# Attention loops on another table of PSUM banks: three for scores, one for values

**Profiler page.** One profiled execution on the slowest core, in us unless ns is written; L12 is line 12 of the kernel. 1 busy time (PEld: TensorE's weight loads), 2 busy tenths in 40 slices (PEclk: granted clock), 3 DMA queues, 4 the chain that ended last, 5 costly groups with the idle time before them and its releaser, 6 DMA issues.

```text
span 3638.8 us, 62854 instructions; the slowest of 8 cores (3605.5 to 3638.8 us)
## 1 busy us (share of the span) xinstructions
PE 3108.8 (85%) x18848; PEld 1479.3 (41%) x18848; DVE 2225.7 (61%) x3192; ACT 1730.9 (48%) x3038; POOL 450.7 (12%) x413
## 2 busy tenths in 40 slices
PE   4888877786889899996878888898887898989998
PEld 2334444444334344443324444444454343434443
DVE  3575676775568464632687767767764367665642
ACT  3667554456345243321226667656775244342421
POOL 0211598890000000000000000000000000000000
PEclk9977797876999999997978979878998999999999
DMA  7555455565444544546000000000111444454545
GB/s 192 188 167 158 127 186 172 173 188 192 159 145 158 173 167 174 180 151 191 7 7 1 7 7 7 2 7 1 25 59 67 148 134 163 144 182 149 191 146 179
DMA packets 121821, 443.40 MB, mean 122 GB/s; under 512 B 15264, under 2 KB 15520, under 8 KB 121120
## 3 DMA queue, kind: packets, MB, share of 16 engines
q1 hardware_dynamic: 81808, 292.57, 23.4%
q0 software_dynamic: 39696, 146.82, 13.7%
HBM read 395.16 MB, written 58.72 MB: 125 GB/s over the span
## 4 chain that ended last, share of the span: by engine, by line
PE 57%; DVE 14%; issue 11%; ACT 7%; DMA 6%; POOL 2%; SPq 1%; DVEq 1%; ACTq 0%; POOLq 0%
PE PA L530 9%; PE PB L721 7%; PE PA L477 7%; PE PA L721 6%; PE PA L762 6%; PE PB L762 6%; PE PB L502 5%; PE PA L553 4%; DVE mx L1197 4%; ACT E L956 3%; PE PB L470 2%; ACT sil L1001 2%; PE PB L594 2%; DMA WGU<-wgu_t 1%; POOL w L1502 1%
## 5 line engine op out<-in xcount | busy, mean ns | idle before, releaser
L956 ACT ACTIVATE E<-PA 128x512 bf16<-128x512 f32 (+3 forms) x1664 | 912.3, 571 | 503.4 <-PE PA L553 268.6
L1197 DVE TENSOR_REDUCE mx<-PB 128x2 f32<-128x1024 f32 (+3 forms) x780 | 886.2, 1158 | 251.5 <-PE PB L502 197.6
L553 PEld LDWEIGHTS PA<-Vp,E 128*128 128x128 bf16 x6272 | 444.5, 108 | 332.8 <-issue 196.7
L553 PE MATMUL PA<-Vp,E 128*128 128x65 bf16 x6272 | 519.0, 208 | 39.0 <-DVE QB L1172 18.6
L721 PE MATMUL PB<-xT,WGU 128*128 128x512 bf16 x2048 | 460.9, 386 | 35.3 <-DVE tgb L1421 21.4
L530 PE MATMUL PA<-QA,KA 65*128 65x512 bf16 (+1 forms) x832 | 383.5, 464 | 74.0 <-ACT E L956 68.6
L477 PE MATMUL PA<-actT,WQK 128*128 128x512 bf16 x1024 | 376.5, 436 | 32.1 <-DVE KB L1172 12.2
L530 PE MATMUL PA<-QB,KB 128*128 128x512 bf16 (+1 forms) x832 | 323.0, 391 | 77.9 <-ACT E L956 72.0
L502 PE MATMUL PB<-KA,QA 64*128 64x512 bf16 (+3 forms) x780 | 329.8, 423 | 32.4 <-DVE mx L1197 30.6
L502 PE MATMUL PB<-KB,QB 64*128 64x512 bf16 (+3 forms) x780 | 331.6, 425 | 0.0
L721 PEld LDWEIGHTS PB<-xT,WGU 128*128 128x128 bf16 x2048 | 200.9, 99 | 293.2 <-issue 69.1
(11 more groups left out here) (167 smaller groups left out, 3325.0 us busy)
## 6 DMA issues: line engine op xcount, KB each, us to landing
WGU<-wgu_t SPq DMA_DIRECT2D x254, 512.0 KB, 3.5
WD<-wd_t SPq DMA_DIRECT2D x128, 512.0 KB, 3.5
win<-wg POOLq DMA_DIRECT2D x64, 512.0 KB, 4.7
win<-wu POOLq DMA_DIRECT2D x64, 512.0 KB, 4.7
win<-wd POOLq DMA_DIRECT2D x64, 512.0 KB, 4.3
X<-x SPq DMA_DIRECT2D x8, 2048.0 KB, 11.8
wgu_t<-wtr POOLq DMA_DIRECT2D x64, 256.0 KB, 2.7
wd_t<-wtr POOLq DMA_DIRECT2D x32, 256.0 KB, 2.6
```

The lines of the kernel that those rows point to most:

```text
L553: mm = pe.matmul(OB[group % 2][:, j * 128:j * 128 + 65], E[t % 4][:, j * 128:(j + 1) * 128], V4[:, kt, 2 * c + hl, 0:65], start=(kt == 0 a ...
L956: act.activation(E[t % 4][:, c0:512], SB[t % 2][:, c0:512], AF.Exp, scale=0.125).then_inc(S["exp"], 1)
L1197: dve.tensor_reduce(mx4[:, qt, :, ch], ps[:, :, 0:w], AXX, ALU.max).then_inc(S["aread"], 1)
```

**Starting point.**

| | before |
|---|---|
| median of three runs | 3665.29 us (3648.7 to 3851.69) |
| profiled execution, its time | 3640.52 us |
| its span, slowest core | 3638.8 us |
| busy: TensorE, VectorE, ScalarE, GpSimd | 3108.8, 2225.7, 1730.9, 450.7 us |
| mean granted TensorE clock, by core | 0.895 to 0.906 |
| exponentials (L956) | first at 195.8 us, last at 2849.1 us |

**Task.**

```python
# x: [8, 2048, 1024] f32; 16 heads of 64
x = x + attn_a(layernorm(x))     # causal, no output projection
x = x + ffn(layernorm(x))
x = x + attn_b(layernorm(x))     # not causal, with w_proj and b_proj
x = x + ffn(layernorm(x))
# attention: q = q / 8; softmax(q k^T) v per head
# ffn: silu(bitlinear(x, w_gate)) * bitlinear(x, w_up), then bitlinear(., w_down), inner 4096,
#   bitlinear: activations rounded to 8 bit by token, weights to -1, 0, 1 by the mean of |w|
```

**Change tried.** Scores get three banks and values one. A table made on the host (banks) says for every tile which bank its score goes to and when it may be issued; the same three banks are lent to the projections and to the turned blocks. Value matmuls come one to three tiles late, at most two tiles' worth in one slot (v_due), and the two slots after the last of a group have none. There are six E tiles. Each projection is evicted half by ScalarE and half by VectorE. Maxima are spread over all but six tiles of a pair, and two projection matmuls fill a tile without maxima. Weights of two pairs are loaded at other pieces.

```diff
@@ -125,38 +125,92 @@
 def a_due(causal):
-    nb, na = len(b_tiles(causal)), len(a_slots(causal))
-    due = [[] for _ in range(nb)]
-    for i in range(na - 1):
-        due[i * (nb - 12) // (na - 1)].append(i)
-    due[nb - 6].append(na - 1)
+    nb, slots = len(b_tiles(causal)), a_slots(causal)
+    nreal = sum(qt >= 0 for qt, _ in slots)
+    due, j = [[] for _ in range(nb)], 0
+    for i, (qt, _) in enumerate(slots[:-1]):
+        if qt >= 0:
+            due[j * (nb - 6) // nreal].append(i)
+            j += 1
+        else:
+            due[(j - 1) * (nb - 6) // nreal + 1].append(i)
+    due[nb - 2].append(len(slots) - 1)
     return due
 def p_due(causal):
+    nb, adue = len(b_tiles(causal)), a_due(causal)
+    mm, ev = [[] for _ in range(nb)], [[] for _ in range(nb)]
+    for k in range(8):
+        i, ic = (10 * k + 1, 0) if causal else (16 * k + 6, 0)
+        while ic < NIC:
+            if not adue[i]:
+                mm[i].append((k, ic, 2))
+                ic += 2
+                last = i
+            i += 1
+        ev[last + 1].append(k)
+    return mm, ev
+def v_due(causal):
     nb = len(b_tiles(causal))
-    mm, ev = [[] for _ in range(nb)], [[] for _ in range(nb)]
-    if not causal:
-        for k in range(8):
-            for ic in range(NIC):
-                mm[16 * k + 6 + ic].append((k, ic, 1))
-            for h in range(2):
-                ev[16 * k + 14 + h].append((k, h))
-        return mm, ev
-    for hl in range(2):
-        w2, w3 = 40 * hl + 12, 40 * hl + 24
-        for i in range(4):
-            mm[w2 + 6 + i].append((4 * hl, 2 * i, 2))
-        for h in range(2):
-            ev[w2 + 10 + h].append((4 * hl, h))
-        for j in range(3):
-            for i in range(2):
-                mm[w3 + 5 + 4 * j + i].append((4 * hl + 1 + j, 4 * i, 4))
-            for h in range(2):
-                ev[w3 + ((7, 8), (11, 12), (15, 15))[j][h]].append((4 * hl + 1 + j, h))
-    return mm, ev
+    kts = [kt for c in range(NPAIR) for _, _, kt in (b_tiles(causal) if c + 1 < NPAIR else last_tiles(causal))]
+    nt, at = len(kts), 0
+    due, ends = [[] for _ in range(nt + 8)], []
+    for t, kt in enumerate(kts):
+        if kt == 0 and t:
+            ends.append(at)
+            at += 3
+        at = max(at, t + 1)
+        while len(due[at]) == 2:
+            at += 1
+        due[at].append(t)
+    ends.append(at)
+    return due, ends
+def banks(causal):
+    nb = len(b_tiles(causal))
+    nt = NPAIR * nb
+    mm, ev = p_due(causal)
+    _, ends = v_due(causal)
+    free, back = [(0, None), (1, None), (2, None)], [[] for _ in range(nt + 16)]
+    when, of, was, u = [[] for _ in range(nt)], {}, {}, 0
+    turned = {}
+    for g, e in enumerate(ends):
+        if not causal and block_done(g) is not None and e + 3 < nt:
+            turned[e + 3] = g
+    while u < 3:
+        b, _ = free.pop(0)
+        of[u], was[u] = b, None
+        u += 1
+    for t in range(nt):
+        free.append((of[t], t))
+        free += back[t]
+        c, i = divmod(t, nb)
+        if t in turned:
+            key = (turned[t],)
+            of[key], was[key] = free.pop(0)
+            back[t + 3].append((of[key], key))
+        if c + 2 < NPAIR:
+            for k, ic0, _ in mm[i]:
+                if ic0 == 0:
+                    key = (c + 2, k)
+                    of[key], was[key] = free.pop(0)
+            for k in ev[i]:
+                back[t + 2].append((of[(c + 2, k)], (c + 2, k)))
+        while free and u < nt:
+            of[u], was[u] = free.pop(0)
+            when[t].append(u)
+            u += 1
+    return when, of, was, turned
...
+    E = [sb("E%d" % i, [128, 512], BF16) for i in range(6)]
     rec = sb("rec", [128, 8], F32)
     w16b = sb("w16b", [128, D], I16)
...
@@ -310,7 +364,8 @@
     PA = nc.alloc_psum_tensor("PA", [128, 2048], F32)
     PB = nc.alloc_psum_tensor("PB", [128, 2048], F32)
-    SB = (PA[:, 0:512], PA[:, 512:1024])
+    SB = (PA[:, 0:512], PA[:, 512:1024], PA[:, 1024:1536])
+    OV = PA[:, 1536:2048]
     OB = (PA[:, 1024:1536], PA[:, 1536:2048])
     AB = (PB[:, 0:1024].rearrange("p (h k) -> p h k", h=2),
           PB[:, 1024:2048].rearrange("p (h k) -> p h k", h=2))
...
             def taken(b):
-                pe.wait_ge(S["qkA" if b % 2 == 0 else "qkD"], 2 * (b // 2 + 1))
+                pe.wait_ge(S["qkA"], b + 1)
+                pe.wait_ge(S["qkD"], b + 1)
...
@@ -520,49 +577,54 @@
                     if t == 0:
                         pe.wait_ge(S["aread"], n.now("slot"))
+                        taken(burst0 + 15)
                     if kt == 0:
                         pe.wait_ge(S["qm%d" % qb], 32 * (rep + c + 1))
-                    if t >= 2:
-                        pe.wait_ge(S["exp"], exp0 + t - 1)
+                    vacated(t)
                     q, k = QK[c % 3][hl], QK[c % 3][2 + hl]
                     edge = causal and kt >= 4 * qb
                     rows = 65 if hl == 0 else 128
-                    mm = pe.matmul(SB[t % 2][:, c0:512], k[0:rows, kt * 128:(kt + 1) * 128],
+                    to = SB[bank_of[t]]
+                    mm = pe.matmul(to[:, c0:512], k[0:rows, kt * 128:(kt + 1) * 128],
                                    q[0:rows, qb * 512 + c0:qb * 512 + 512],
                                    start=True, stop=not edge, skip_group_check=True)
                     if edge:
-                        mm = pe.matmul(SB[t % 2][:, c0:c0 + 128], ident[:, :], diagk[:, :],
+                        mm = pe.matmul(to[:, c0:c0 + 128], ident[:, :], diagk[:, :],
                                        start=False, stop=True, skip_group_check=True)
                     mm.then_inc(S["sB"], 1)
-                def value(t, group):
+                def vacated(key):
+                    last = held_by[key]
+                    if isinstance(last, int):
+                        pe.wait_ge(S["exp"], exp0 + last + 1)
+                    elif last is not None and len(last) == 2:
+                        taken(burst0 + 8 * last[0] + last[1])
+                    elif last is not None:
+                        pe.wait_ge(S["trc"], trc0 + turned_blocks.index(last[0]) + 1)
+                def value(t):
                     c, i = divmod(t, nb)
                     hl, qb, kt = (tiles if c + 1 < NPAIR else ends)[i]
                     c0 = first_col(qb, kt)
                     pe.wait_ge(S["exp"], exp0 + t + 1)
                     if kt == 0:
-                        if group >= 2:
-                            pe.wait_ge(S["norm"], norm0 + group - 1)
-                        taken(n.now("burst") - 1)
-                        if group < 2:
-                            taken(n.now("burst") - 2)
-                        if not causal and group >= 2 and block_done(group - 2):
-                            pe.wait_ge(S["trc"], n.now("trp"))
+                        pe.wait_ge(S["norm"], norm0 + n.now("group"))
+                        n.up("group")
                     last = kt == (4 * qb + 3 if causal else NTT - 1)
                     for j in range(c0 // 128, 4):
-                        mm = pe.matmul(OB[group % 2][:, j * 128:j * 128 + 65], E[t % 4][:, j * 128:(j + 1) * 128],
+                        mm = pe.matmul(OV[:, j * 128:j * 128 + 65], E[t % 6][:, j * 128:(j + 1) * 128],
                                        V4[:, kt, 2 * c + hl, 0:65], start=(kt == 0 and j == 0), stop=last,
                                        skip_group_check=True)
                     mm.then_inc(S["pv"], 1)
-                def turn_block(g):
+                def turn_block(g, to):
                     pe.wait_ge(S["norm"], norm0 + g + 1)
                     for j in range(4):
-                        mm = pe.matmul(OB[g % 2][:, j * 128:(j + 1) * 128], ONq[:, 4 * block_done(g)[1] + j, :],
+                        mm = pe.matmul(to[:, j * 128:(j + 1) * 128], ONq[:, 4 * block_done(g)[1] + j, :],
                                        ident[:, :], start=True, stop=True, skip_group_check=True)
                     mm.then_inc(S["trp"], 1)
-                    n.up("trp")
...
@@ -631,18 +693,20 @@
                         pe.wait_ge(S["lcp"], 32 * f + 32)
                     maxima(0, i)
                 pe.wait_ge(S["vcp"], 32 * (f + 1))
-                group = -1
+                n["group"] = 0
+                turned_blocks = [g for g in range(8 * NPAIR) if block_done(g) is not None]
                 score(0)
                 score(1)
+                score(2)
                 for t in range(nt):
                     c, i = divmod(t, nb)
-                    if (tiles if c + 1 < NPAIR else ends)[i][2] == 0:
-                        group += 1
-                    if t + 2 < nt:
-                        score(t + 2)
-                    value(t, group)
-                    if not causal and group and block_done(group - 1) and (tiles if c + 1 < NPAIR else ends)[i][2] == 3:
-                        turn_block(group - 1)
+                    for u in when[t]:
```

(144 more changed lines are left out.)

**Estimate beforehand.** The second loop was taken as bound by TensorE's work, clock and waits. Gains of 45 (waits), 20 (clock) and 25 us (causal loop) sum to 90 us off 3665: 3575 us, range 3490 to 3665.

**After the run.** The kernel now needs 3.9% less time.

| | before | after |
|---|---|---|
| median | 3656.99 us (4 runs) | 3499.55 us (4 runs) |
| ratio, 95% interval | | 0.9607 (0.9557 to 0.9656) |
| profiled execution | 3640.52 us | 3498.14 us |
| first to last exponential, causal loop | 707.2 us | 652.2 us |
| the same, loop without a mask | 978.0 us | 877.8 us |

On the slowest cores the whole gain lies in the two loops, 55 and 100 us; the rest became 13 us longer, as the first exponential comes 9 us later, the stage between the loops takes 7 us more and the one behind them 3 us less.

The account below looks back on a forecast made before the run.

Parts of the forecast that it names:

- The causal loop is 656 us long and the other 861: Both attention loops: they take 656 and 861 us of the profiled execution; the second is bound by TensorE's work, clock and waits.
- 45 us of the second loop's waits go: Second loop: of 78 us of waits for exponentials (57), evictions into QB (11) and normalisation (9.5), 45 us are kept as gain.
- The clock returns 20 us, in the second loop: Second loop: fewer gaps lift TensorE's mean granted clock of 0.87 by two or three hundredths, about 20 us of 745.
- The causal loop gets no clock back: Causal loop: no clock gain was reckoned there; the clock term of about 20 us was for the second loop only.
- From a gap to the lower clock: TensorE: a 4 us stretch, busy 2.61 us, is followed by one granted 0.55 without idling; fewer gaps should lift the clock.
- The causal loop can give only 25 us, as GpSimd paces its middle: Causal loop: GpSimd's weight pieces limit it; that part shrinks by some 15 us, the tiles before and after by 10 more.
- Evictions: Second loop: values wait 11 us for evictions into QB; splitting evictions between two engines helps, with no size of its own.
- The way to a loss: 1 us for each of 128 group ends, 3700 us: Group ends: normalisation behind a VectorE maximum costs 1 us each, 128 us of stalls, clock falling: 3700 us; no separate chance.

**Why the prediction was right in direction and too small in size.**

**The main cause of the 0.961.** It is two halves that need each other. With the new banks alone (third bank only lent to projections and turned blocks, one value bank, values late with two free slots after each group) the kernel took 0.983 of the time before. With the old banks, evictions split between ScalarE and VectorE and maxima and projections spread evenly in the loop without a mask, it took 0.982. The product is 0.965. But in the loop without a mask (median of the cores) they gave only 7 and 13 us, and together 68: there the even spreading is worth 46 us on the new banks (920 against 874 us) and nothing on the old ones (942 and 942), and the split evictions are worth 27 us on the new ones (901 against 874). The banks pay only because of the two free slots: without them the change measured 1.021.

**The causal loop is 656 us long and the other 861.** This first step failed: on the slowest core they take 707 and 978 us from first to last exponential. The first frame ended 51 us early and the second began 118 us late, so every term was read from too short a stretch. In the whole second loop the waits that the change acts on are 102.5 us (72.8 + 14.4 + 5.8 + 9.5) and not 78, and a row of 5.8 us for evictions into KB had been left out.

**45 us of the second loop's waits go.** The mechanism held, and so did the size, as far as it can be told. On the slowest cores the scores' wait for exponentials fell from 72.8 to 26.0 us, the values' wait for evictions from 20.2 (14.4 + 5.8) to none, with 5.7 us that scores now wait for them, and the turned blocks' 9.5 us went. The new wait for the value bank took 40.7 us of it and the maxima 12 us more (5.5 + 0.7 before, 11.5 + 7.0 after). Recorded idle time fell by 22 us; a further 23 us are hidden in the busy time, so that about 46 us went (estimate: TensorE stopped 188 times for 326, and at each stop some 0.17 us of the wait count as busy, since a matmul of 128x512 is recorded as 0.38 us while the next starts after 0.22).

**The clock returns 20 us, in the second loop.** On the slowest cores this was mis-sized: the granted clock there rose from 0.86 to 0.92 and not by 0.02 to 0.03, worth some 55 us (estimate: 848 x (1 - 0.86 / 0.92)). On the median core it rose from 0.902 to 0.925, as forecast, worth 20 us of 808; two of the eight cores before, the slowest among them, had 0.86. That the size holds on the median core is partly luck, as the reason given, fewer gaps, is not borne out: with the new banks alone (old spreading, no third score in flight, evictions by one engine) that loop had 14 us less idle time than before (118 for 132) and a lower clock, 0.87 for 0.90.

**The causal loop gets no clock back.** The forecast reckoned the clock for the second loop only, and put it at nothing in the causal loop, where it was lowest. This was the largest miss. It rose from 0.80 to 0.84 there, worth some 27 us of the 55 that this loop gave, as far as TensorE's work sets its time (estimate: 567 x (1 - 0.80 / 0.84)); on the median core, 0.79 to 0.84, the loop gave 65.

**From a gap to the lower clock.** The step that the forecast had read, a gap and then the lower clock, is seen again after the change. Stretches of 4 us around one group's end: busy us by engine, then granted clock.

```profile
2259.00:2263.00 4.00, 3.52 (x30) 1.97 (x28) 1.47 (x3) 3.81 (x8) 0.53 (x1) 1.00 0.64 104
2263.00:2267.00 4.00, 2.80 (x26) 1.50 (x26) 3.29 (x5) 1.93 (x4) 0.00 (x0) 0.70 0.14 27
2267.00:2271.00 4.00, 4.00 (x22) 1.64 (x21) 1.49 (x3) 1.86 (x4) 0.00 (x0) 0.50 0.01 4
```

And the same place in order of time, start and duration in us:

```profile
2262.31 1.23 DVE L1255 TENSOR_REDUCE mx<-PB 128x2 f32<-128x1024 f32 x1 [0.96 <-PE PB L559]
...
2263.72 0.42 DVE L1283 TENSOR_TENSOR ON<-PA,rec 128x256 bf16<-128x256 f32 x1
...
2264.30 0.41 PE L616 MATMUL PA<-Vp,E 128*128 128x65 bf16 x8 [1.20 <-DVE ON L1283]
```

The normalisation stands behind a maximum of 1.23 us on VectorE, TensorE waits 1.20 us, and the clock goes from full (2.4 GHz) to half (1.2 GHz) until about 2271 us. The Trainium skill, TensorE: Matmul & The Clock Gate, section "HAM oscillation — how this bites in real kernels", describes waits for a DMA that recur between stretches of matmuls and put the array back to half rate each time. This trace agrees in this place; others don't. Without the two free slots TensorE waited 1.44 and then 1.78 us for the value bank at the ends of two neighbouring groups, was busy only 2.56 and 2.01 of 4 us, and the clock stayed full, to 2280 us at least:

```profile
2260.00:2264.00 4.00, 2.56 (x30) 1.33 (x29) 2.88 (x5) 1.87 (x4) 0.00 (x0) 1.00 0.00 1
...
2272.00:2276.00 4.00, 2.01 (x21) 1.06 (x19) 3.51 (x5) 2.68 (x6) 0.00 (x0) 1.00 0.00 0
```

Over the whole kernel the clock goes with the waits only in part: it was 0.919 to 0.929 over the cores with 74 us of waits at the value bank, 0.889 to 0.903 with 199 us (each tile's values in its own slot) and 0.872 to 0.888 with 225 us (late, no free slots), but 0.899 to 0.904 with 78 us (new banks alone, 45.8 + 31.8). On its slowest core that kernel had 24 us less idle time in the loops than before (245 for 269) and no higher clock. So what sets the clock stays open, and no run separates what it gave by itself.

**The causal loop can give only 25 us, as GpSimd paces its middle.** It gave 55. From tile 168 on, where the weight pieces begin, to tile 548 it took 424 us before and 393 after, and GpSimd was busy 377 and then 374 of them:

```profile
396.80:821.10 424.30, 342.87 (x2639) 177.85 (x2640) 305.93 (x436) 211.18 (x412) 377.41 (x284) 0.83 0.58 178
```

```profile
381.40:774.70 393.30, 323.36 (x2629) 161.38 (x2627) 304.34 (x430) 213.20 (x413) 374.38 (x282) 0.85 0.61 190
```

So the middle shrank by 31 us and not 15; with GpSimd 95% busy there is little left. The tiles ahead of it gave 24 (201 to 176 us), not 10, and those behind it nothing. That GpSimd paces the middle is argued from its busy share; no run took its work away. The even spreading, worth 47 us in the loop without a mask, gained nothing in the causal loop (645.9 us with the old spreading, 652.2 us with the new), and why is not shown.

**Evictions.** They were named but not priced. One projection of before in the causal loop, both halves on VectorE, and one after, on both engines:

```profile
605.09 0.68 DVE L1172 CAST QA<-PA 64x512 bf16<-64x512 f32 x1 [0.17 <-PE PA L477]
...
608.46 0.69 DVE L1172 CAST QB<-PA 64x512 bf16<-64x512 f32 x1
```

```profile
2258.79 0.59 ACT L962 ACTIVATE KA<-PA 64x512 bf16<-64x512 f32 x1
2258.80 0.69 DVE L1231 CAST KB<-PA 64x512 bf16<-64x512 f32 x1 [0.82 <-PE PA L535]
```

The bank was held until 609.15, 4.1 us after the first copy began; after, 0.7 us. These two are near the ends of the range: over the 96 evictions of the loops the bank was held 1.8 us in mean before (1.3 to 4.6) and 1.4 after (0.7 to 5.0). With evictions by one engine on the new banks the kernel took 3542.8 us, 43 us more; on the old banks splitting them gave 1.4%. The Trainium skill, PSUM — Partial Sum Buffer, section "PSUM bank collisions raise a hardware error", lets two engines use one bank together in different 32-partition quadrants; here partitions 0 to 63 and 64 to 127 of one bank were read at the same time, and the copies took 0.59 us (ScalarE) and 0.69 us (VectorE), as those before.

**The way to a loss: 1 us for each of 128 group ends, 3700 us.** In the change as made they cost 74 us, 0.6 us each. Without the two free slots they cost 225 us, 1.8 us each, and the kernel took 3716 to 3739 us: the danger was real, and two slots in the table keep it away.

**What to carry to other kernels.**

A second accumulator bank can be given up if the order of the work leaves TensorE something else to do while the only one is emptied; count how long the emptying takes with what stands ahead of it on its engine, and leave that many slots free at the group's end, as a uniform lag of one tile did not help here. Split the eviction of a bank between two engines by partitions when the matmuls wait for the bank and not for the engines. When a schedule change moves several things, try its parts on the old base and on the new: here the even spreading was worth 1.6% on the new banks and 0.4% on the old, and neither half could have been credited with the whole. Compare several cores before a term is sized by the slowest: here its clock was not the others'.

**What the runs showed that had not been expected.**

- Values a tile late without free slots are slower than values in the slot of their own tile, 1.021 against 1.006, with 225 against 199 us of waits at the value bank.
- Two ways to the same time: 0.983 at the clock of before (new banks alone), 0.982 at a clock 0.01 higher (old banks, with even spreading and split evictions); and in the loop without a mask the two together are worth far more than their sum, 68 us against 7 and 13.
- A halved wait did not show as less waiting: 73 us less behind exponentials, 73 us more behind the value bank, and the profiled execution 142 us shorter.
- The slowest core of the kernel before stood 21 us above the median of its cores, that of the change 6 us, so some 15 of the 142 us are cores that no longer lag.
